# Raw weight pieces of the second gated layer placed in the retention's second raw buffer, the first two fetched in the retention's last turn

## The chip, the core and the metric

The program runs on one core of a Trainium2 chip. A core has TensorE (PE, with its weight loads shown apart as PEld), VectorE (DVE), ScalarE (ACT), GpSimd (POOL) and SyncE (SP, which only issues DMAs here). The metric is the device time of one execution in microseconds (us). Every engine runs its own list of instructions in order and waits on semaphores that other engines or DMAs raise.

## The reference, cut to what matters

Two layers are computed on an activation x of 2 sequences, 1024 positions, 256 features, all in float32. The first layer is a gated mixing with a recurrence, then a mixture of 16 experts. The second is what this case is about:

```
h = layernorm(x) * (1 + ca) + sa
q, k, v, g = rmsnorm(h) @ q_w, k_w, v_w, g_w          # 8 heads, 32 and 64 wide
o = chunk_retention(rope(q), rope(k), v)              # in order over the positions
h = (rmsnorm(o) * silu(g)) @ o_w + h
h = h + (silu(gate) * up) @ down_w                    # first gated layer, 256 -> 2 x 704 -> 256
x = x + ga * h
h = layernorm(x) * (1 + cb) + sb
gate, up = h @ ((wq_gate - 128) * s_gate), h @ ((wq_up - 128) * s_up)   # second gated layer
x = x + gb * ((silu(gate) * up) @ ((wq_down - 128) * s_down))           # its weights are int32 codes
```

## The kernel before

The kernel is written engine by engine; each phase gives five functions (sync, gpsimd, vector, scalar, tensor), and an engine's program is its functions of the three phases in a row: the opening (first layer), `retention` (the second layer's retention, 8 turns of 2 x 128 rows), and `gated_mlp`, which takes both gated layers of the second layer. Nothing is reordered by a scheduler: what stands first in a function is issued first. A phase hands a few of its first instructions to the phase ahead of it through `early` and `beyond` (`beyond(v, "norm")` puts the first norm of `gated_mlp` into the last turn of `retention`).

`gated_mlp` works in 8 items of 512 rows (4 of the first gated layer, "mlp", then 4 of the second, "ffn"), each in 6 steps of the hidden width. Step number `g` runs over all 48. In a step TensorE makes gate and up (`gate_up`), ScalarE the silu (`gate`) and the high half of the product (`hidden_high`), VectorE the product (`product`), GpSimd the low half (`hidden_low`), and TensorE two steps later the part of the down product (`down_from`). A product of two float32 operands is three matmuls of high and low halves (`product3`, L109). At step 3 of an item TensorE transposes the normed rows of the next item (`turn`, L1521), for which VectorE has made `mlp_xn` at step 2 (`norm`, L1354).

The weights of a gated layer are made ready while an earlier phase runs. The class `Cut` does it in 8 pieces: DMA into one of two raw buffers in turn (`load`, L1202), for the int32 codes the subtraction of 128 into `cut3_full` on VectorE (`scale`, L1210), the high half on ScalarE (`take_hi`, L1218), and the low half on VectorE (`take_lo`, L1223). The semaphore `lo` counts two clears of the raw buffers' last columns (`clear`, L1197) and then a piece for each `take_lo`; `load(t)` waits until `lo` is at least t + 1, and at least 2. The retention's `Cut` ("cut2") takes the first gated layer's weights, a piece a turn; its two raw buffers are `ret_cut2_raw0` and `ret_cut2_raw1`, the last one being the topmost memory of the phase. The second `Cut` ("cut3") takes the codes of the second gated layer during the first gated layer, at the steps `PIECES = (1, 4, 7, 9, 13, 15, 18, 20)`. Its raw buffers are memory of `gated_mlp`, which lies where buffers of the retention were.

On SyncE, `gated_mlp.sync` (L1289) first waits for the last output rows of the retention (`r`, L1845), then issues 9 small DMAs of scales (L1295 to L1299), and then the pieces. Piece 0 is used by VectorE at step 1 (`cut.scale`), ahead of the product of step 2 and the norm of the next item.

Of the kernel before, what the change touches and what calls it, by code (L numbers as in the profile page):

```python
# [20 lines left out]
I32 = mybir.dt.int32  # L21
# [5 lines left out]
P = 128  # L27
# [15 lines left out]
HC = (INTER + P - 1) // P  # L43
# [1185 lines left out]
def gated_mlp(nc, sem, a, bank, keep, m, kinds, out, spent, last):  # L1229
# [23 lines left out]
    m.add("s_in", [2, HC])  # L1253
    m.add("s_down", [D])
    m.add("ffn_gate", [B, D])
    cut = Cut(nc, sem, m, a, "cut3", "ffn", keep["w_ffn"], keep["w_ffn_down"], True)

    def signal(name, per_turn=1):
        used = Signal(spent[name].sem, per_turn)
# [13 lines left out]
    def quad(i): return slice(2 * (i % Q), 2 * (i % Q) + 2)  # L1273
    def x_of(i, s): return keep["x"][:, s, quad(i), :]
# [12 lines left out]
    def two(ap): return ap.rearrange("p (a d) -> p a d", d=D)  # L1287

    def sync(sp):  # L1289
        sp.wait_ge(last.outputs.sem, last.outputs.now(J - 1, B - 1))  # L1290
        last_rows = IW - (HC - 1) * RC
        for g in range(IG):
            for which in range(2):
                scales = a["s_ffn"][(2 * g + which) * IW:(2 * g + which + 1) * IW]
                sp.dma_start(m["s_in"][g * RC:(g + 1) * RC, which, 0:HC - 1],  # L1295
                             scales[0:(HC - 1) * RC].rearrange("(j p) -> p j", p=RC), allow_slow_non_contiguous=True).then_inc(ready, 16)
                at = which * RC + g * last_rows
                sp.dma_start(m["s_in"][at:at + last_rows, which, HC - 1:HC], scales[(HC - 1) * RC:IW].unsqueeze(1)).then_inc(ready, 16)
        sp.dma_start(m["s_down"][:], a["s_ffn_down"].partition_broadcast(P)).then_inc(ready, 16)  # L1299
        for t in range(cut.PIECES):  # L1300
            cut.load(sp, t)
        for q in range(Q):
            i = ITEMS - Q + q
            for s in range(B):
                sp.wait_ge(x_out.sem, x_out.now(i, s))
                sp.dma_start(out[s].rearrange("(j p) d -> p j d", p=P)[:, quad(i), :], x_of(i, s)).then_inc(stored, 16)
        sp.wait_ge(stored, 16 * B * Q)
# [32 lines left out]
    def vector(v, early=None):  # L1340
# [7 lines left out]
        def norm(i):  # L1348

            v.wait_ge(rstd.sem, rstd.now(i))  # L1350
            if i:
                v.wait_ge(xT.sem, xT.now(i - 1))
            if kind(i) == "mlp":
                nc.vector.tensor_tensor(m["xn"][:].rearrange("p (s j) d -> p s j d", s=B), keep["r2"][:, :, quad(i), :],  # L1354
                                        m["rstd"][:].rearrange("p (s j) -> p s j", s=B).unsqueeze(3).to_broadcast([P, B, 2, D]),
                                        ALU.mult).then_inc(xn.sem, 1)
            else:
                for n in range(2 * B):
                    last = nc.vector.tensor_scalar(m["xn"][:, n, :], x_of(i, n // 2)[:, n % 2, :], m["mv"][:, n, 0:1],
                                                   m["rstd"][:, n:n + 1], ALU.subtract, ALU.mult)  # L1360
                last.then_inc(xn.sem, 1)
# [48 lines left out]
        def add_to_x(i):  # L1410
# [6 lines left out]
            for s in range(B):  # L1417
                nc.vector.tensor_tensor(x_of(i, s), x_of(i, s), m["tmp"][s][:], ALU.add).then_inc(x_out.sem, 1)

        if early == "norm":  # L1420
            norm(0)
            return
        if early == "low":
            features_low(0)
            return
        cut.clear(v)
        for g in range(G):
            i, j = divmod(g, HC)
            if g == Q * HC:
# [142 lines left out]
def retention(nc, sem, a, bank, keep, m, slot_out, passed):  # L1572
# [24 lines left out]
    raws = [m.add("cut2_raw0", [HC * P])]  # L1597
# [4 lines left out]
    cut = Cut(nc, sem, m, a, "cut2", "mlp", keep["w_mlp"], keep["w_mlp_down"], False, raws)  # L1602
# [148 lines left out]
    def vector(v, beyond=None, k=None):  # L1751
        step = v_step

        def moments_of_x(t):
            v.wait_ge(added.sem, added.now(t))
            moments(nc, v, step, keep["spare"], [(m["stats"][s][:], m["mv"][s][:], x_of(t, s)) for s in slots], moment)
# [15 lines left out]
        def scaled(t):  # L1772
            if t == 0:
                v.wait_ge(passed.late_kept, 2 * B)
            v.wait_ge(moment.sem, moment.now(t, NS - 1))
            for s in slots:
                last = nc.vector.scalar_tensor_tensor(m["xn"][s][:], x_of(t, s), m["mv"][s][:, 0:1], keep["shift_scale"][:, s, 1, :],
                                                      ALU.subtract, ALU.mult)
            step(last)
# [12 lines left out]
        def features_low(t, s):  # L1792
            if t == 0:
                v.wait_ge(f_hi.sem, f_hi.now(0, NS - 1))
            low(t, s, flats(m["f"][s]), features_bank(t, s), f_hi, f_lo)

        def out_low(t, s):
            low(t, s, flats(m["oT"][s]), bk(s, 1)[:], oT_hi, oT_lo)

        def rope(t, s):  # L1800

            if s == 0:
                v.wait_ge(rope_in, t * 16 + 16)
            v.wait_ge(hrstd.sem, hrstd.now(t, s))
            v.wait_ge(qk.sem, qk.now(t, s))
            by = of_turn("hrstd", t, s)
            nc.vector.scalar_tensor_tensor(m["work"][s][:, 0, :], bk(s, 1)[:], by, m["rope"][:, 0, :], ALU.mult, ALU.mult)
            split = [x.rearrange("p (h c d) -> p h c d", c=2, d=DK // 2) for x in (m["work"][s][:, 1, :], bk(s, 1)[:], m["rope"][:, 1, :])]
            for c in range(2):
                last = nc.vector.scalar_tensor_tensor(split[0][:, :, c, :], split[1][:, :, 1 - c, :], by, split[2][:, :, c, :],  # L1810
                                                      ALU.mult, ALU.mult)
            last.then_inc(terms.sem, 1)

        def mask(t, s):
            v.wait_ge(scores.sem, scores.now(t, s))
            for h in (2, 3):
                last = nc.vector.tensor_tensor(score_view(m["work"][s])[:, :, h, :], by_head(bk(s, h)), m["causal"][:], ALU.mult)
            last.then_inc(copied_v.sem, 1)

        def add_to_state(t, s):  # L1820

            v.wait_ge(st_done.sem, st_done.now(t, s))
            step(nc.vector.tensor_tensor(m["kv"][s][:], bk(s, 1)[:], flat(m["state_mask"][:]), ALU.mult))
            for g in range(HG):
                last = nc.vector.scalar_tensor_tensor(m["state"][s][:, g, :], m["state"][s][:, g, :], m["state_gain"][:, g:g + 1],
                                                      m["kv"][s][:, g * 4 * DV:(g + 1) * 4 * DV], ALU.mult, ALU.add)
            last.then_inc(st_sum.sem, 1)

        def head_sums(t, s):
            v.wait_ge(square.sem, square.now(t, s))  # L1830
            nc.vector.tensor_reduce(m["hsum"][s][:], m["work"][s][:, 0, :].rearrange("p (h d) -> p h d", d=DV), AX.X,
                                    ALU.add).then_inc(hsum.sem, 1)

        def gated_out(t, s):
            v.wait_ge(hrms.sem, hrms.now(t, s))
            v.wait_ge(sgate.sem, sgate.now(t, s))
            heads = lambda x: x.rearrange("p (h d) -> p h d", d=DV)
            step(nc.vector.tensor_tensor(heads(m["on"][s][:]), heads(bk(s, 0)[:]),
                                         m["hrms"][s][:].unsqueeze(2).to_broadcast([P, H, DV]), ALU.mult))
            nc.vector.tensor_tensor(m["on"][s][:], m["on"][s][:], of_turn("sgate", t, s), ALU.mult).then_inc(on.sem, 1)  # L1840

        def add_to_h(t, s):

            v.wait_ge(proj.sem, proj.now(t, s))
            nc.vector.tensor_tensor(r2_of(t, s), bk(s, 1)[:, 0:D], r2_of(t, s), ALU.add).then_inc(r2_out.sem, 1)  # L1845
# [20 lines left out]
        for t in range(J):  # L1866
            ahead, norms = t + 1 < J, t + 2 < J
            for s in slots:
                mask(t, s)
            if ahead:  # L1870
                add_to_state(t, 0)
                for s in slots:
                    features_low(t + 1, s)
            cut.take_lo(v, t)
            if not ahead:
                beyond(v, "norm")
            head_sums(t, 0)
            if ahead:
                add_to_state(t, 1)
            head_sums(t, 1)  # L1880
            for s in slots:
                gated_out(t, s)
                if ahead:
                    rope(t + 1, s)
                elif s == 0:
                    beyond(v, "low")
            out_low(t, 0)
            if norms:
                moments_of_x(t + 2)
            out_low(t, 1)  # L1890
            if norms:
                scaled(t + 2)
            add_to_h(t, 0)
            if norms:
                modulated(t + 2)
            add_to_h(t, 1)
# [323 lines left out]
```

## Time and profile before

| | us |
|---|---|
| Three timed runs, median | 627.84 |
| lowest, highest | 627.0, 629.78 |
| The profiled execution's own time | 626.99 |
| its span, first to last instruction | 625.2 |

TensorE is busy in 89% of the span, VectorE in 62%, GpSimd in 46%, ScalarE in 42%. In the page's 40 equal slices of the span TensorE stands at 9 tenths or more in slices 29 to 39, from 438 us on, but for the last. In the views, L12 is line 12 of the kernel before, and a time is counted from the span's start. The retention's last turn lies at about 399 to 417 us, the gated layers from 410 us to the end. Such a page is read from the chain of waits: an engine's idle time matters only where that chain goes through it.

### The profile page before, as it was taken

Reading aid. Unit: us, or ns where it says so; the run is one execution under the profiler, and the core shown is the slowest. Engines: PE = TensorE matmul, PEld = TensorE weight load, DVE = VectorE, ACT = ScalarE, POOL = GpSimd, SP = SyncE. Lnnn points to the kernel's source line nnn. Section 1 sums busy time; section 2 is a strip of 40 time slices with the busy share of each in tenths; the row PEclk is TensorE's granted clock in tenths of the full one; section 3 lists DMA queues with packets and bytes.
Section 4 is the critical chain, followed back from the end, with each engine's and each line's share of the span. In section 5 each row is a group of like instructions: output and inputs, shape, how many; then the busy total and the mean of one; then the engine's idle time right before and its main releaser. Section 6 shows DMA issues by size and latency. Waiting matters only on the chain.

```text
span 625.2 us, 10049 instructions
## 1 busy us (share of the span) xinstructions
PE 553.5 (89%) x3360; PEld 469.1 (75%) x3360; DVE 385.5 (62%) x1086; ACT 260.9 (42%) x609; POOL 286.7 (46%) x337
## 2 busy tenths in 40 slices
PE   2887885654999999999999999987999999999996
PEld 2565774524888888888888888866888888888885
DVE  3826688850344665877877987652565586565532
ACT  1363422102666655555445444442444433333331
POOL 2202216671003686888889664423334334344422
PEclk9988997575999999999999999998999999999999
DMA  8959701133566732302211211002110200010111
GB/s 247 259 163 313 238 1 60 71 107 117 153 203 180 234 119 77 84 17 72 84 32 46 58 40 20 2 0 51 26 20 8 40 7 1 1 35 0 35 35 34
DMA packets 81234, 51.39 MB, mean 82 GB/s; under 512 B 52384, under 2 KB 77216, under 8 KB 81056
## 3 DMA queue, kind: packets, MB, share of 16 engines
q1 hardware_dynamic: 76496, 41.59, 24.2%
q0 software_dynamic: 3072, 8.39, 4.3%
q10 hardware_dynamic: 1616, 0.78, 0.5%
q8 instruction: 28, 0.46, 0.3%
q14 instruction: 22, 0.18, 0.1%
HBM read 32.12 MB, written 18.61 MB: 81 GB/s over the span
## 4 chain that ended last, share of the span: by engine, by line
PE 71%; DVE 11%; issue 7%; POOL 4%; ACT 3%; DMA 1%; SPq 1%; ACTq 1%; POOLq 0%; DVEq 0%
PE bank L109 42%; PE bank L1098 6%; PE bank L2045 4%; POOL slot_in L486 4%; PE bank L1111 3%; PE bank L2042 2%; PE bank L2031 2%; PE bank L1086 2%; PE bank L1998 2%; PE bank L1521 1%; PE bank L966 1%; PE bank L2023 1%; PE bank L1105 1%; PE bank L1092 1%; DVE x L628 1%
## 5 line engine op out<-in xcount | busy, mean ns | idle before, releaser
L1318 POOL TENSOR_TENSOR mlp_h_lo<-mlp_hid,mlp_h_hi 128x512 fp32r<-128x512 f32 (+1 forms) x48 | 64.2, 1336 | 131.1 <-ACT mlp_h_hi L1489 131.1
L1653 POOL DMA_INDIRECT ret_y<-slot_out,slot x32 | 33.2, 1037 | 59.6 <-DMA slot_out<-front_yout 51.8
L1489 ACT CAST mlp_h_hi<-mlp_hid 128x512 fp32r<-128x512 f32 (+1 forms) x48 | 29.8, 620 | 49.1 <-DVE mlp_hid L1392 28.8
L1394 DVE SCALAR_TENSOR_TENSOR mlp_hid<-bank,mlp_s_in,mlp_sil 128x512 f32<-128x512 f32 (+1 forms) x24 | 18.0, 751 | 42.4 <-ACT mlp_sil L1481 42.4
L768 DVE TENSOR_TENSOR front_e_hid<-front_e_silu,bank 128x96 f32<-128x96 f32 x47 | 11.9, 253 | 49.5 <-ACT front_e_silu L889 49.1
L1098 PE MATMUL bank<-w_exp,front_e_f 128*128 x188 | 42.0, 348 | 0.2
L109 PE MATMUL bank<-w_qkvg_hi,ret_f_hi 128*128 128x512 f32 x96 | 38.3, 399 | 0.0
L109 PE MATMUL bank<-w_qkvg_hi,ret_f_lo 128*128 128x512 f32 x96 | 37.5, 391 | 0.0
L1392 DVE TENSOR_TENSOR mlp_hid<-mlp_sil,bank 128x512 f32<-128x512 f32 (+1 forms) x24 | 16.4, 684 | 34.2 <-ACT mlp_sil L1481 34.1
L109 PE MATMUL bank<-w_qkvg_lo,ret_f_hi 128*128 128x512 f32 x96 | 37.4, 389 | 0.0
L109 PE MATMUL bank<-mlp_f_hi,w_mlp_hi 128*128 128x512 f32 x88 | 35.5, 404 | 0.8 <-DVE mlp_f_lo L1368 0.8
L486 POOL DMA_INDIRECT slot_in<-front_h,slot x32 | 31.7, 991 | 9.4 <-issue 9.4
L109 PE MATMUL bank<-mlp_f_hi,w_ffn_hi 128*128 128x512 f32 x88 | 35.2, 400 | 0.0
L109 PE MATMUL bank<-mlp_f_lo,w_mlp_hi 128*128 128x512 f32 x88 | 34.7, 395 | 0.0
L109 PE MATMUL bank<-mlp_f_lo,w_ffn_hi 128*128 128x512 f32 x88 | 34.5, 392 | 0.0
L109 PE MATMUL bank<-mlp_f_hi,w_mlp_lo 128*128 128x512 f32 x88 | 34.4, 391 | 0.0
L109 PE MATMUL bank<-mlp_f_hi,w_ffn_lo 128*128 128x512 f32 x88 | 34.3, 390 | 0.0
L1098 PEld LDWEIGHTS bank<-w_exp,front_e_f 128*128 128x128 f32 x188 | 31.0, 199 | 4.0 <-issue 3.6
L881 ACT COPY front_e_f<-bank 128x256 f32<-128x256 f32 x47 | 17.5, 372 | 36.4 <-PE bank L1086 29.8
L1481 ACT ACTIVATE mlp_sil<-bank,mlp_s_in 128x512 f32<-128x512 f32 (+1 forms) x24 | 16.5, 687 | 37.8 <-PE bank L109 37.8
L2045 PEld LDWEIGHTS bank<-ret_v,ret_work 128*128 128x128 f32 x256 | 31.1, 192 | 0.8
L1086 PE MATMUL bank<-ident,front_xin 128*128 128x128 f32 x94 | 19.1, 285 | 13.2 <-DMA front_xin<-slot_in 13.0
(280 smaller groups left out, 1699.9 us busy)
## 6 DMA issues: line engine op xcount, KB each, us to landing
slot_in<-front_zeros SPq DMA_DIRECT2D x1, 6016.0 KB, 20.8
front_xin<-slot_in SPq DMA_DIRECT2D x47, 128.0 KB, 2.3
slot_out<-front_yout SPq DMA_DIRECT2D x47, 128.0 KB, 2.3
ret_rope<-in_rope SPq DMA_DIRECT2D x8, 512.0 KB
x<-in_x SPq DMA_DIRECT2D x8, 256.0 KB, 8.5
out<-x SPq DMA_DIRECT2D x8, 256.0 KB, 2.3
w_exp<-in_w_gate SPq DMA_DIRECT2D x8, 192.0 KB, 4.0
w_exp<-in_w_up SPq DMA_DIRECT2D x8, 192.0 KB, 4.1
```

The source lines that it names most:

```text
L109: done = nc.tensor.matmul(out, lhs[x], rhs[y], start=(first and i == 0 and k == 0), stop=(last and i == n - 1 and k == 2), skip_group_chec ...
L486: nc.gpsimd.indirect_dma_start(slot_in, bass.IndirectOffsetOnAxis(ap=keep["slot"][:, k, t, b:b + 1], axis=0), m["h"][:, t, b, :], None).th ...
L881: nc.scalar.copy(flat(m["e_f"][i % 2][:]), EX(i)[:, 0:D]).then_inc(e_f.sem, 1)
L1086: last = nc.tensor.transpose(EX(i)[:, c * P:(c + 1) * P], m["xin"][i % AHEAD][:, c * P:(c + 1) * P], keep["ident"][:])
L1098: last = nc.tensor.matmul(GU(i)[:, 0:2 * FE], m["e_f"][i % 2][:, c, :], lay0["w_exp"][:, bass.ds(expert, 1), c * 2 * FE:(c + 1) * 2 * FE]. ...
L1111: nc.tensor.matmul(Y(i)[:, 0:D], m["e_h"][i % 2][0:FE, :], lay0["w_exp"][0:FE, bass.ds(expert, 1), EC:EW].rearrange("p e f -> p (e f)"), s ...
L1318: nc.gpsimd.tensor_tensor(m["h"][1][part, j, :], m["hid"][g % 2][part, :], f32(m["h"][0][part, j, :]), ALU.subtract).then_inc(h_lo.sem, 1)
L1394: nc.vector.scalar_tensor_tensor(hid, up, m["s_in"][part, 1, j:j + 1], sil, ALU.mult, ALU.mult).then_inc(prod.sem, 1)
L1481: nc.scalar.activation(m["sil"][g % 2][hidden(j), :], GU(g)[0][src, :], ACT.Silu, scale=1.0 if kind(i) == "mlp" else m["s_in"][src, 0, j:j ...
L1489: nc.scalar.copy(m["h"][0][hidden(j), j, :], m["hid"][g % 2][hidden(j), :]).then_inc(h_hi.sem, 1)
L1653: nc.gpsimd.indirect_dma_start(y_of(t)[:, k, b, :], None, slot_out[0:passed.pages_by(t) * P, :], bass.IndirectOffsetOnAxis(ap=keep["slot"] ...
L2045: last = nc.tensor.matmul(bk(s, 0)[:, n * DV:(n + 1) * DV], score_view(m["work"][s])[:, n // 4, n % 4, :], m["v"][s][:, n * DV:(n + 1) * D ...
```

## The change

The raw buffers of the second `Cut` are no longer memory of their own in `gated_mlp`. Both lie from the start of `ret_cut2_raw1` on: buffer 0 exactly on it, buffer 1 in the free memory behind it. The clears of their last columns, which VectorE did after the retention, ahead of the first product, now stand in the retention's last turn behind the two head sums, with a wait for the last `take_lo` of the retention's own `Cut`, which reads `ret_cut2_raw1`. SyncE issues pieces 0 and 1 ahead of its wait for the retention's last output rows; the other pieces keep their place behind the scales. Nothing is computed in another way.

```
-    cut = Cut(nc, sem, m, a, "cut3", "ffn", keep["w_ffn"], keep["w_ffn_down"], True)
+    raws = [m.over("ret_cut2_raw1", f"cut3_raw{n}", [HC * P], skip=4 * HC * P * n, dt=I32) for n in range(2)]
+    cut = Cut(nc, sem, m, a, "cut3", "ffn", keep["w_ffn"], keep["w_ffn_down"], True, raws)
...
     def sync(sp):
+        for t in range(2):
+            cut.load(sp, t)
         sp.wait_ge(last.outputs.sem, last.outputs.now(J - 1, B - 1))
...
-        for t in range(cut.PIECES):
+        for t in range(2, cut.PIECES):
             cut.load(sp, t)
...
+        if early == "clear":
+            cut.clear(v)
+            return
...
-        cut.clear(v)
         for g in range(G):
...
             head_sums(t, 1)
+            if not ahead:
+                v.wait_ge(cut.lo.sem, cut.done())
+                beyond(v, "clear")
             for s in slots:
                 gated_out(t, s)
```

The lists of VectorE and SyncE are the only ones that change; all else is equal but for the line numbers, which grow by 3 in `gated_mlp` and by 5 in `retention`.

VectorE before, from the last turn's head sums (`ret_hsum`) to the second product of the gated layer (`mlp_hid`):

```order
L1831 TENSOR_REDUCE ret_hsum<-ret_work 128x8 x2
L1838 TENSOR_TENSOR ret_on_59<-bank,ret_hrms 128x512
L1840 TENSOR_TENSOR ret_on_59<-ret_on_59,ret_sgate 128x512
L1368 SCALAR_TENSOR_TENSOR mlp_f_lo<-bank,norm,mlp_f_hi 128x512 x2
...
L1845 TENSOR_TENSOR r<-bank,r 128x256 x2
L1197 MEMSET mlp_cut_raw 128x128 x2
L1392 TENSOR_TENSOR mlp_hid_71<-mlp_sil_69,bank 128x512
L1392 TENSOR_TENSOR mlp_hid_72<-mlp_sil_70,bank 128x512
L1210 TENSOR_SCALAR mlp_cut_full<-mlp_cut_raw 128x512
```

VectorE of the changed kernel at the same place (raw buffers 0 and 1 bear the numbers 78 and 79):

```order
L1836 TENSOR_REDUCE ret_hsum<-ret_work 128x8 x2
L1197 MEMSET mlp_cut_raw_78 128x128
L1197 MEMSET mlp_cut_raw_79 128x128
L1843 TENSOR_TENSOR ret_on_59<-bank,ret_hrms 128x512
L1845 TENSOR_TENSOR ret_on_59<-ret_on_59,ret_sgate 128x512
L1371 SCALAR_TENSOR_TENSOR mlp_f_lo<-bank,norm,mlp_f_hi 128x512 x2
...
L1850 TENSOR_TENSOR r<-bank,r 128x256 x2
L1395 TENSOR_TENSOR mlp_hid_71<-mlp_sil_69,bank 128x512
L1395 TENSOR_TENSOR mlp_hid_72<-mlp_sil_70,bank 128x512
L1210 TENSOR_SCALAR mlp_cut_full<-mlp_cut_raw_78 128x512
```

The two clears have moved from behind the last output rows `r` to the place between the head sums and the normed heads `ret_on`.

SyncE before, from the last piece of the first gated layer's weights on:

```order
L1202 DMA ret_cut_raw<-in_w_mlp_down 32x4x32
L1295 DMA mlp_s_in<-in_s_ffn 64x5x1
L1298 DMA mlp_s_in<-in_s_ffn 32x1
...
L1299 DMA mlp_s_down<-in_s_ffn_down 128x256
L1202 DMA mlp_cut_raw<-in_w_ffn 128x2x64 x8
L1202 DMA mlp_cut_raw<-in_w_ffn 128x2x48
```

SyncE of the changed kernel at the same place:

```order
L1202 DMA ret_cut_raw<-in_w_mlp_down 32x4x32
L1202 DMA mlp_cut_raw_78<-in_w_ffn 128x2x64 x4
L1202 DMA mlp_cut_raw_79<-in_w_ffn 128x2x64 x4
L1298 DMA mlp_s_in<-in_s_ffn 64x5x1
L1301 DMA mlp_s_in<-in_s_ffn 32x1
...
L1302 DMA mlp_s_down<-in_s_ffn_down 128x256
L1202 DMA mlp_cut_raw_78<-in_w_ffn 128x2x48
```

The eight DMAs of pieces 0 and 1 have moved ahead of the nine of the scales.

## Rows read from the trace of the kernel before

**Rows 1.** Chain of waits, 396 to 440 us: start us, us, what.

```profile
406.83 0.04 DVE ret_hsum L1831
...
407.43 0.69 DVE ret_on L1838
...
408.75 1.41 DVE mlp_f_lo L1368 x2
...
410.30 2.99 PE bank L109 x12
...
424.87 4.04 DMA mlp_cut_raw<-in_w_ffn
...
431.22 1.23 DVE mlp_xn L1354
...
432.50 1.97 PE bank L1521 x8
```

**Rows 2.** Timeline of PE: start us, us, instruction, idle before and its releaser.

```profile
432.50 1.97 PE L1521 MATMUL bank<-ident,mlp_xn 128*128 128x128 f32 x8 [4.57 <-DVE mlp_xn L1354]
```

**Rows 3.** Timeline of DVE, the same columns.

```profile
417.26 0.31 DVE L1197 MEMSET mlp_cut_raw<- 128x128 int32 x2
417.49 0.63 DVE L1392 TENSOR_TENSOR mlp_hid<-mlp_sil,bank 128x512 f32<-128x512 f32 x1
420.89 0.69 DVE L1392 TENSOR_TENSOR mlp_hid<-mlp_sil,bank 128x512 f32<-128x512 f32 x1 [2.78 <-ACT mlp_sil L1481]
429.01 0.43 DVE L1210 TENSOR_SCALAR mlp_cut_full<-mlp_cut_raw 128x512 f32<-128x512 int32 x1 [7.43 <-DMA mlp_cut_raw<-in_w_ffn]
432.36 1.76 DVE L1223 TENSOR_TENSOR w_ffn_lo<-mlp_cut_full,w_ffn_hi 128x512 fp32r<-128x512 f32 x1
443.40 0.69 DVE L1223 TENSOR_TENSOR w_ffn_lo<-mlp_cut_full,w_ffn_hi 128x512 fp32r<-128x512 f32 x1
454.67 0.42 DVE L1210 TENSOR_SCALAR mlp_cut_full<-mlp_cut_raw 128x512 f32<-128x512 int32 x1
```

**Rows 4.** Waits of DVE and SP's DMA queue, whole span: us, times, longest us.

```profile
DVE mlp_cut_full L1210 <- DMA mlp_cut_raw<-in_w_ffn: 7.4, 1, 7.4
...
SPq L1295 <- DVE r L1845: 37.4, 1, 37.4
```

**Rows 5.** Timeline of SP's DMA issues.

```profile
417.32 0.60 SPq L1295 DMA_DIRECT2D mlp_s_in<-in_s_ffn  x1
417.95 0.61 SPq L1298 DMA_DIRECT2D mlp_s_in<-in_s_ffn  x1
...
422.94 39.45 SPq L1202 DMA_DIRECT2D mlp_cut_raw<-in_w_ffn  x23
```

**Rows 6.** Chain of waits of the whole span.

```profile
434.47 24.60 PE bank L109 x138
459.07 0.87 PE bank L1521 x8
459.94 24.10 PE bank L109 x138
```

**Rows 7.** Stretches: us, busy by engine, PEclk, DMA share, GB/s.

```profile
410.00:427.90 17.90, 17.60 (x100) 15.25 (x100) 5.09 (x11) 4.60 (x14) 3.75 (x4) 1.00 0.19 29
...
432.50:434.12 1.62, 1.62 (x9) 1.62 (x9) 1.62 (x2) 0.00 (x0) 1.07 (x1) 0.50 0.00 0
...
459.07:484.04 24.97, 24.97 (x148) 21.84 (x147) 14.94 (x21) 11.00 (x24) 9.95 (x9) 1.00 0.10 17
```

**Rows 8.** Timeline of POOL.

```profile
407.87 1.64 POOL L1685 TENSOR_TENSOR ret_hrms<-ret_heps,neg_half 128x8 f32<-128x8 f32 x1
...
423.85 1.01 POOL L1329 TENSOR_TENSOR mlp_rstd<-mlp_ve,neg_half 128x4 f32<-128x4 f32 x1
432.04 1.53 POOL L1318 TENSOR_TENSOR mlp_h_lo<-mlp_hid,mlp_h_hi 128x512 fp32r<-128x512 f32 x1 [7.18 <-ACT mlp_h_hi L1489]
```

**Rows 9.** Timeline of ACT.

```profile
421.62 0.62 ACT L1489 CAST mlp_h_hi<-mlp_hid 128x512 fp32r<-128x512 f32 x1 [0.75 <-DVE mlp_hid L1392]
```

## The prediction

> **What bounds the kernel now.** I read the slices of TensorE first, then the chain of waits around the border between the retention and the gated layers, where the change lies. The reader is to see there that the chain, which otherwise runs on TensorE, leaves it: from the last turn's head sums on VectorE through the low half of the first features to the first gate and up matmuls at 410.30 us, and then through a DMA of raw codes that lands at 424.87 + 4.04 = 428.91, the subtraction of 128 at 429.01, the norm of the next item at 431.22, to the transposes at 432.50 [rows 1, 3]. The timeline of TensorE gives the price of that detour at its end: 4.57 us idle ahead of the transposes, released by `mlp_xn` [rows 2]. The timeline of VectorE gives its beginning: the product of step 1 ends at 420.89 + 0.69 = 421.58, and then the engine stands still for 7.43 us until the codes are there [rows 3]. All that is queued behind the subtraction waits with it: on ScalarE the high half of the piece and behind it the silu of step 2, on VectorE the product of step 2 and the norm, on TensorE the transposes.
>
> Why the codes are late is on SyncE. It has nothing to do for 37.4 us before the last output rows of the retention [rows 4], then issues the scales from 417.32 on, one each 0.63 us, and the first piece only from 422.94 on [rows 5].
>
> **The change, part by part.**
>
> *The stall.* Pieces 0 and 1 are issued as soon as the two clears are done, which now follow the head sums of 406.83. I put that at about 407.7. Eight DMAs at 0.63 us end at 412.7. The slowest landing on the chain took 4.04 us [rows 1], so piece 0 (four DMAs) is there by 407.7 + 2.5 + 4.0 = 414.2 and piece 1 by 416.8. VectorE wants piece 0 at 421.58. Even with twice that landing time the codes are early. The 9 DMAs of the scales and all later pieces keep their order behind the retention's last rows; eight issues fewer stand ahead of piece 2, and the scales are first read at step 2 of the next item.
>
> What is late next, then? From the start of the subtraction to the end of the norm the trace has 429.01 to 431.22 + 1.23 = 432.45, 3.44 us [rows 1, 3]. From 421.6 on that gives 425.0, but two other things come in: ScalarE does the high half of step 1 until 421.62 + 0.62 = 422.24 [rows 9], 0.2 us behind the moment at which it could take the piece, and the norm needs the root on GpSimd, which ends at 423.85 + 1.01 = 424.86 [rows 8]. So the norm ends at about 424.9 + 1.2 = 426.1. TensorE gets to the transposes at 432.50 - 4.57 = 427.93. A slack of 1.8 us is left: the whole 4.57 us go. The same shape occurs without a stall one item later: a subtraction at 454.67 in the same step of the item [rows 3], with TensorE going into its transposes without a pause [rows 6].
>
> *The clock behind the stall.* TensorE restarts at a granted clock of 0.50 (the 1.2 GHz level), where it had 1.00 (2.4 GHz) before the pause and 1.00 in the next item [rows 7]. The transposes take 1.97 us in place of 0.87, and the 138 matmuls behind them 24.60 in place of 24.10 [rows 1, 6]: 1.10 + 0.50 = 1.60 us. I count them as gained, because the pauses that remain in the last turn, all ahead of 410.30, left the granted clock at 1.00 in 410 to 427.9. The Trainium skill, "TensorE: Matmul & The Clock Gate", Part 1, says that "the default state is throttled, and activity releases the throttle"; by it the slow stretch belongs to the pause and goes with it, 6.17 us in all, and without it, were the slow stretch a matter of the item, 4.57 us would be all. The rows of the next item, at full clock throughout, agree with the rule.
>
> *The clears.* They and their wait now stand between the head sums and the normed heads, and the chain goes through just these [rows 1]. Two clears cost 417.49 - 417.26 = 0.23 us from the start of the first to the start of the next instruction [rows 3]. The wait is for an instruction that VectorE itself ended earlier in the turn, so it costs an issue at most. Everything behind is on the path: the normed heads, the low half, TensorE's start at 410.30, and from there TensorE is unbroken until 427.93. So 0.23 us is paid in full. Bounds: below, nothing, if TensorE makes it up (it idles there anyway, and the release might come from the transposes' side); not under nothing, since the 0.23 us freed at 417.26 lies off the path: TensorE is unbroken there, and VectorE idles for 2.78 us ahead of its next product [rows 3]. Above, the head norm on GpSimd that runs from 407.87 for 1.64 us [rows 8]: were VectorE's clears to wait for it, the next instruction would start at 409.5 and not at 407.43 [rows 1], 2.1 us. I take 0.23, the row of the operation itself.
>
> A rule bears on that upper bound. The nearest rows that show VectorE held by GpSimd are the two low halves of 128x512: 1.76 us beside GpSimd's 1.53 us, and 0.69 alone [rows 3, 8]; that stretch of 2.5 would make the clears 0.6. The Trainium skill, "SBUF — State Buffer", Who interferes with whom, says that an instruction of VectorE with at most one SBUF input, outside the two-port modes, does not contend with GpSimd; a clear has no input, so by the rule the price would stay 0.23, and by the rows' stretch it would be 0.6; no row of before has a clear beside GpSimd.
>
> *The memory.* Buffers move within SBUF; no instruction gets another shape. I take nothing for it.
>
> **The sum.** 4.57 + 1.60 - 0.23 = 5.94 us. TensorE has no pause in the next item (24.97 us busy in a stretch of 24.97 [rows 7]), and the slices show it so from there to the end, so the gain passes on whole. Against the profiled execution: 626.99 - 5.9 = 621.1, with a span of 619.3. The median of the three runs is 0.85 above that execution and would give 621.9. I start from the middle, 627.4, and predict 621.5.
>
> **Rivals.**
>
> *The norm becomes the next wait.* Its slack is 1.8 us, and it stands beside GpSimd's root and low half, with a row that shows a stretch of 1.07 us there. Two such stretches, or a silu that is late as well, leave TensorE a pause; at 2 us, with the clock kept, the gain is 2.57 + 1.60 - 0.23 = 3.9 and the time 623.5. Against it stands the next item, where everything fits.
>
> *The last turn gets longer.* The clears cost 2.1 us behind GpSimd: 4.57 + 1.60 - 2.1 = 4.1, 623.3. The pause before 410.30 would then be long enough that the clock might fall there instead, for another 1.6: 624.9. For it speaks only that GpSimd is busy at that moment.
>
> *The transfer is not what is late.* The profile names the codes as releaser from a semaphore; if the engines at 421.6 were held by something else that ends at the same time, such as VectorE's own next instructions not being at hand, the stall stays, and the clears are paid: 0.23 to 2.1 us slower, 627.6 to 629.5. It decides if the subtraction still starts at 427 us or later. Against it: the landing at 428.91 and the start at 429.01 stand 0.10 us apart, and of the eight subtractions this is the only one that waits for a DMA [rows 4]. That the loads do not start early, because SyncE is held, ends there too without the cost; rows 4 speak against it.
>
> **How the numbers follow.** My forecast has 0.80, the late norm 0.09, the longer turn 0.06, the transfer that is not late 0.05. The forecast's own range is 620.5 to 622.8, from the base (626.99 to 627.84) and the clears (0 to 0.6). To hold 8 in 10 against noise in the runs (they lay 2.8 us apart) and toward the first two rivals I take 619.8 to 624.2. A measurement can tell about 0.5%, 3.1 us, from no change: the forecast and most of the first two rivals lie beyond it, so faster 0.87, within 0.09, slower 0.04 (the upper end of the third rival and noise).
>
> **What the changed profile would show.** Right: eight issues of pieces 0 and 1 from about 407.7, the clears behind the head sums with 0.2 to 0.3 us between their start and the normed heads, the subtraction at about 421.6 to 422 with no DMA as releaser, the norm's end before 426.5, transposes at about 428.1 without a pause and in about 0.9 us, the next ones 24.97 us later, a granted clock of 1.00 from 410 on, a span of 619.3. Wrong: a pause of TensorE over 0.5 us ahead of those transposes (the norm), the first gate matmul later than 410.9 (the clears), a subtraction still at 429.

## The result and the profile after

The changed kernel takes 621.99 us in the median of 7 runs (616.59 to 624.83) against 627.84 of the kernel before in 7 runs beside it (626.44 to 630.99). The ratio is 0.9899 with a 95% interval of 0.9863 to 0.9936: 6.3 us shorter, somewhere from 4.0 to 8.6. The prediction was 621.5 in 619.8 to 624.2.

The profiled execution took 619.48 us. Its span:

```profile
span 617.7 us, 10049 instructions
```

That is 7.5 us under the span of before, and not all of it is the change's. The chain of waits of the changed kernel around the border, which answers to [rows 1] (start us, us, what):

```profile
396.00 1.43 DVE ret_work L1822 x4
...
403.65 0.04 DVE ret_hsum L1836
...
404.31 0.30 DVE mlp_cut_raw L1197 x2
404.61 0.56 DVE ret_on L1843
...
405.80 1.41 DVE mlp_f_lo L1371 x2
...
407.35 4.58 PE bank L109 x12
...
412.37 14.16 PE bank L109 x84
426.53 0.87 PE bank L1526 x8
```

Three things are to be seen. First, no DMA and no issue of SyncE is left on the chain behind 407.35; TensorE goes from the last output rows straight into the next item's transposes. Second, the clears are on the chain. Third, the twelve first gate and up matmuls take 4.58 us, where the profile of before had 2.99 [rows 1]. The last turn's scores (`ret_work`, the row at 396.00) stood at 399.18 in the execution of before: 3.18 us of the 7.5 were gained ahead of them, in code that is the same in both kernels. The row of before is:

```profile
399.18 1.44 DVE ret_work L1817 x4
```

From there to the end of the span it is 226.02 us before and 221.70 after: 4.32 us. I call this the stretch from the scores on, and use it below, since it leaves out what varies ahead of it.

VectorE and GpSimd of the changed kernel, by time, which answer to [rows 3] and [rows 8]:

```profile
404.31 0.30 DVE L1197 MEMSET mlp_cut_raw<- 128x128 int32 x2
404.53 0.63 DVE L1843 TENSOR_TENSOR ret_on<-bank,ret_hrms 128x512 f32<-128x512 f32 x1
...
419.31 0.69 DVE L1395 TENSOR_TENSOR mlp_hid<-mlp_sil,bank 128x512 f32<-128x512 f32 x1 [2.78 <-ACT mlp_sil L1486]
419.91 0.42 DVE L1210 TENSOR_SCALAR mlp_cut_full<-mlp_cut_raw 128x512 f32<-128x512 int32 x1
...
423.30 2.30 DVE L1357 TENSOR_TENSOR mlp_xn<-r,mlp_rstd 128x1024 f32<-128x1024 f32 x1 [0.91 <-POOL mlp_rstd L1332]
```

```profile
404.41 0.20 POOL L1689 TENSOR_TENSOR ret_heps<-ret_hsum,head_eps 128x8 f32<-128x8 f32 x1 [0.66 <-DVE ret_hsum L1836]
...
423.23 1.28 POOL L1321 TENSOR_TENSOR mlp_h_lo<-mlp_hid,mlp_h_hi 128x512 fp32r<-128x512 f32 x1
```

The subtraction at 419.91 follows its product at once, with no wait; before, there were 7.43 us [rows 3]. SyncE's DMA issues (SPq) show why, beside [rows 5]:

```profile
404.64 5.14 SPq L1202 DMA_DIRECT2D mlp_cut_raw<-in_w_ffn  x8
415.96 0.62 SPq L1298 DMA_DIRECT2D mlp_s_in<-in_s_ffn  x1
...
426.23 12.85 SPq L1202 DMA_DIRECT2D mlp_cut_raw<-in_w_ffn  x12
```

Pieces 0 and 1 are issued by 409.8, ten microseconds ahead of their first reader. The granted clock by stretches of the changed kernel (us, busy time of the engines, PEclk, DMA share, GB/s):

```profile
403.00:407.35 4.35, 1.52 (x12) 1.07 (x11) 3.67 (x8) 2.45 (x4) 2.60 (x3) 1.00 0.16 27
407.35:411.93 4.58, 4.58 (x14) 3.61 (x15) 1.75 (x3) 0.00 (x0) 0.00 (x0) 0.63 0.47 89
411.93:426.53 14.60, 14.60 (x91) 12.99 (x89) 7.09 (x10) 6.66 (x17) 5.02 (x5) 1.00 0.09 11
```

In the twelve matmuls the clock is 0.63 in the mean: most of the time it stood at the lower level, 1.2 GHz, after a stretch in which TensorE had been busy for 1.52 of 4.35 us. TensorE's pause in that stretch, ahead of the transposes of the first normed heads (`ret_on`), has grown by the clears. Here it is before, and then in the changed kernel, with the next item's transposes behind it, which come without a pause:

```profile
408.89 0.66 PE L1998 MATMUL bank<-ident,ret_on 128*128 128x128 f32 x4 [1.85 <-DVE ret_on L1840]
```

```profile
405.94 0.66 PE L2006 MATMUL bank<-ident,ret_on 128*128 128x128 f32 x4 [2.08 <-DVE ret_on L1845]
...
426.37 1.03 PE L1526 MATMUL bank<-ident,mlp_xn 128*128 128x128 f32 x8
```

Behind the twelve matmuls the clock stays full, and the next item is 0.5 us shorter than in [rows 6]:

```profile
427.40 24.12 PE bank L109 x138
451.52 0.88 PE bank L1526 x8
```

So the slow stretch behind the stall is gone, and a slow stretch ahead of it has come. Whether the change brought that one was the open question.

### The profile page after: what moved, and what is told of

Read it like the earlier page. It is cut to its first block, busy times and chain, and to the rows that moved or that the text cites. A ratio compares the mean times of both kernels' runs of the same rounds, so it can differ in the third digit from the quotient of the medians.

```text
span 617.7 us, 10049 instructions
## 1 busy us (share of the span) xinstructions
PE 550.0 (89%) x3360; PEld 466.5 (76%) x3360; DVE 385.6 (62%) x1086; ACT 261.2 (42%) x609; POOL 286.1 (46%) x337
## 4 chain that ended last, share of the span: by engine, by line
PE 73%; DVE 12%; issue 6%; POOL 4%; ACT 3%; DMA 2%; POOLq 0%; DVEq 0%; SPq 0%; ACTq 0%
PE bank L109 45%; PE bank L1098 6%; PE bank L2053 4%; POOL slot_in L486 4%; PE bank L1111 3%; PE bank L2050 2%; PE bank L2039 2%; PE bank L1086 2%; PE bank L2006 2%; DMA front_wmod<-in_wmod 1%; PE bank L1526 1%; PE bank L2031 1%; PE bank L1105 1%; DVE front_h L645 1%; DVE front_centred L640 1%
```

## Experiments

The theory: pieces 0 and 1 were late because of their place on SyncE, and the stall with its slow clock behind it was all of the gain. The rivals: the memory or the place of the clears does it; early fetching is needed; and, for the first gate matmuls, that the change lowers the clock there or that chance does.

**Loads back behind the scales (e1_loads_back).** The changed kernel, without its new place on SyncE.

```
     def sync(sp):
-        for t in range(2):
-            cut.load(sp, t)
...
-        for t in range(2, cut.PIECES):
+        for t in range(cut.PIECES):
```

> The changed kernel with pieces 0 and 1 issued behind the scales again; the memory and the early clears stay. If the codes were what was late, the stall is back: the subtraction at step 1 waits some 7 us for a DMA, TensorE idles 4.3 to 4.6 us ahead of the next item's transposes, and the time is that of before plus the clears, 627.5 to 629. If something else in the change made it faster (the memory, the place of the clears), the time stays near 622 and TensorE does not idle there.

Measured: 628.82 us, ratio to before 1.0012 (0.9985 to 1.0038). VectorE and TensorE by time:

```profile
432.51 0.43 DVE L1210 TENSOR_SCALAR mlp_cut_full<-mlp_cut_raw 128x512 f32<-128x512 int32 x1 [7.67 <-DMA mlp_cut_raw<-in_w_ffn]
```

```profile
436.00 1.97 PE L1524 MATMUL bank<-ident,mlp_xn 128*128 128x128 f32 x8 [4.58 <-DVE mlp_xn L1355]
```

The stall is back to a hundredth of [rows 2] and the gain is gone. Memory and clears alone gain nothing. The first twelve gate and up matmuls are slow here too, 5.42 us at a clock of 0.52, and no transfer runs beside them (a DMA share of 0.00), so the transfers that the change starts there aren't needed for that:

```profile
411.38:416.80 5.42, 5.42 (x14) 4.21 (x15) 1.74 (x3) 0.32 (x1) 0.00 (x0) 0.52 0.00 0
```

**Ahead of the scales only (e2_only_ahead_of_scales).** The kernel before; memory, clears and the wait for the retention's rows stay.

```
         sp.wait_ge(last.outputs.sem, last.outputs.now(J - 1, B - 1))
+        for t in range(2):
+            cut.load(sp, t)
         last_rows = IW - (HC - 1) * RC
...
-        for t in range(cut.PIECES):
+        for t in range(2, cut.PIECES):
```

> The kernel before with one edit on SyncE: pieces 0 and 1 ahead of the nine scales, still behind the retention's last rows; memory and clears as before. Piece 0's four issues run from about 417.3 in the trace of before and land by 423.9 at the latest, 5 us earlier; the subtraction then ends at 424.3, the norm 3 us later at 427.3, while TensorE gets to the transposes at 427.9. Theory: the scales ahead in the queue were the cause, so all of the 4.57 + 1.60 = 6.2 us are had without the clears' 0.23: 621 to 622. Rival: the codes must be fetched in the retention's turn; then a pause of TensorE of 1 us or more stays and the time is 623 or more.

Measured: 622.57 us, ratio 0.9918 (0.9893 to 0.9944). SyncE, then VectorE, GpSimd and TensorE by time:

```profile
416.18 5.16 SPq L1202 DMA_DIRECT2D mlp_cut_raw<-in_w_ffn  x8
```

```profile
420.56 0.43 DVE L1210 TENSOR_SCALAR mlp_cut_full<-mlp_cut_raw 128x512 f32<-128x512 int32 x1 [0.45 <-DMA mlp_cut_raw<-in_w_ffn]
...
423.42 1.23 DVE L1356 TENSOR_TENSOR mlp_xn<-r,mlp_rstd 128x1024 f32<-128x1024 f32 x1 [0.56 <-POOL mlp_rstd L1331]
```

```profile
423.59 2.20 POOL L1320 TENSOR_TENSOR mlp_h_lo<-mlp_hid,mlp_h_hi 128x512 fp32r<-128x512 f32 x1 [0.20 <-ACT mlp_h_hi L1491]
```

```profile
426.28 1.03 PE L1523 MATMUL bank<-ident,mlp_xn 128*128 128x128 f32 x8
```

The subtraction still waits 0.45 us for its DMA, but the norm ends at 424.65 and TensorE enters the transposes at 426.28 without a pause. Two lines on SyncE take the whole stall away; the new memory and the early clears aren't needed for it. The rival falls. The time lies 0.6 above the upper end of what was expected. The first gate matmuls can account for that: they took 4.54 us in this profile and not 2.99, in a kernel with no clears in the turn.

**Clears where VectorE waits (e3_clears_in_gap).**

```
             head_sums(t, 0)
             if ahead:
                 add_to_state(t, 1)
+            else:
+                v.wait_ge(cut.lo.sem, cut.done())
+                beyond(v, "clear")
             head_sums(t, 1)
-            if not ahead:
-                v.wait_ge(cut.lo.sem, cut.done())
-                beyond(v, "clear")
```

> The changed kernel with the clears between the two head sums of the last turn, where VectorE waits 1.89 us for ScalarE's squares. Theory: the clears then cost nothing, the pause of TensorE ahead of the normed heads' transposes is 1.85 us again and not 2.08, its first gate matmuls come 0.2 us earlier, counted from the last turn's scores; TensorE's clock stays full through the first gate matmuls (2.99 us for twelve, not 4.58), if the longer pause was what lowered it, and the time is 0.2 to 1.8 us under the changed kernel's. Rival: the clock's fall depends on chance from execution to execution; then it may fall here too, and the gain is 0.2.

Measured: 622.65 us, ratio 0.9915 (0.9883 to 0.9947). TensorE by time, and the chain of waits:

```profile
409.09 0.66 PE L2006 MATMUL bank<-ident,ret_on 128*128 128x128 f32 x4 [1.85 <-DVE ret_on L1845]
```

```profile
410.50 4.58 PE bank L109 x12
```

The clears are free here: the first gate matmul comes 410.50 - 399.37 = 11.13 us behind the scores (399.37 in this profile), 11.35 in the changed kernel, 11.12 before. That part held. The other did not: the clock fell behind a pause of 1.85 us as well, which is the rival that was named.

**The changed kernel again (e4_changed_again, a3_changed_again, a4_changed_again).**

> The changed kernel once more, for a second profile. From the last turn's scores on it should repeat: clears 0.2 us, no stall, the next item's transposes without a pause. If the fall of the clock ahead of the first gate matmuls (4.58 us for twelve in place of 2.99) comes from the pause of 2.08 us, it is here again; if it is chance, it may be missing, and the stretch from the last turn's scores to the end is 1.6 us shorter. What lies ahead of the last turn varies by some us from execution to execution in untouched code.

> The changed kernel a third time, for the clock at the first gate matmuls behind a pause of 2.08 us. In the profiles so far the twelve took 4.5 us or more behind 2.08 us (3 of 3) and 2.99, 3.01, 3.97, 4.54 and 4.58 behind 1.85 us. If the change makes the fall surer, 4.5 us or more here; if it is chance alone, 3.0 to 4.6 as behind the shorter pause.

> As the run before it: 4.5 us or more for the twelve gate matmuls if the change makes the fall surer, anything from 3.0 on if it is chance.

Measured: 622.37 us in 6 runs, ratio 0.9908 (0.9872 to 0.9944); the two others, one execution each, 622.35 and 623.02. TensorE and the chain of the first of the three:

```profile
410.63 1.12 PE L2006 MATMUL bank<-ident,ret_on 128*128 128x128 f32 x4 [2.08 <-DVE ret_on L1845]
```

```profile
412.04 5.28 PE bank L109 x12
```

The clock fell in all three, 5.28, 5.32 and 4.58 us for the twelve; in the first two it was down already in the transposes ahead of them (1.12 us and not 0.66). No stall in any.

**The kernel before again (b1_before_again, b2_before_again, b3_before_again).**

> The kernel before, once more, for its clock ahead of the first gate matmuls. In its first profile the twelve matmuls took 2.99 us at full clock; in five profiles of the changed kernel and its variants 4.54 to 5.42 us. If the fall comes with the last turn's pauses in any version, by the moment at which the pause meets the clock's control, it is here in most executions (4.5 us or more). If the change brings it, the twelve take 3.0 us here again.

> As the run before it: twelve gate matmuls in 4.5 us or more if the fall of the clock is not of the change, 3.0 us if it is.

> The kernel before a fourth time: 3.0 to 4.6 us for the twelve gate matmuls, by chance; the stretch from the last turn's scores to the end is 226.0 us plus what the twelve take over 2.99.

Measured, one execution each: 624.7, 629.82 and 626.95 us. The chain of waits of the first, and a line each of the others:

```profile
406.26 3.01 PE bank L109 x12
...
428.83 1.97 PE bank L1521 x8
430.80 26.02 PE bank L109 x138
```

```profile
410.59 3.97 PE bank L109 x12
```

```profile
409.29 4.03 PE bank L109 x12
```

Neither expectation of the first two came out pure: the twelve take 3.01, 3.97 and 4.03 us, so the clock falls in the kernel before too, in some executions and for less. And the slow stretch behind the stall, 24.60 us for 138 matmuls in [rows 6], took 26.02 here: the profile on which the prediction was made was a mild one in both places. The third's stretch was expected at 226.0 plus what the twelve take over 2.99, 227.04, and is 227.03. By the same sum the first two would have 226.0 and 227.0; they have 227.87 and 228.63, over that by what the clock behind the stall took (1.4 and 1.5 us more than in [rows 6]) and by a longer stall (0.42 and 0.13 us).

**Pauses filled (e5_pauses_filled).** On the version ahead of the scales only:

```
                 beyond(pe, "turn")
+                for n in range(14):
+                    nc.tensor.transpose(bk(0, 1)[:, 0:P], keep["ident"][:], keep["ident"][:])
...
                 out_turned(t, s)
+                if not ahead and s == 0:
+                    for n in range(6):
+                        nc.tensor.transpose(bk(0, 0)[:, 0:P], keep["ident"][:], keep["ident"][:])
```

> The version with pieces 0 and 1 ahead of the scales only, plus 20 transposes of the identity whose results nobody reads: 14 in TensorE's pause of 1.85 us ahead of the last turn's first normed heads, 6 in the one of 0.75 us behind these. Theory: the pauses lower the clock, so with them filled the granted clock stays at 1.00, the twelve gate matmuls take 3.0 us, and the time is 1.5 to 2.3 us under that version's (622.6): 620.3 to 621.1. Rival: the fall is not of these pauses, the clock falls all the same and the time is 622.6 or more, the more so if the transposes push the path.

Measured: 621.05 us, ratio 0.9886 (0.9842 to 0.993). Stretches ahead of the twelve matmuls and with them:

```profile
406.80:410.87 4.07, 3.65 (x32) 3.20 (x31) 3.44 (x6) 2.42 (x4) 2.55 (x3) 1.00 0.00 0
410.87:413.84 2.97, 2.97 (x14) 2.44 (x15) 1.74 (x3) 0.00 (x0) 0.00 (x0) 1.00 0.00 0
```

With TensorE busy for 3.65 of the 4.07 us ahead, the clock stays at 1.00 and the twelve take 2.97 us. The stretch from the scores on is 619.6 - 399.74 = 219.86 against 221.44 without the filling: 1.58 us, as expected from one profile each. The timed runs of this version alone would not have told it (622.57 and 621.05, with intervals that overlap).

**Seven clears (e7_seven_clears).** Five more ahead of the two.

```
                 v.wait_ge(cut.lo.sem, cut.done())
+                for n in range(HC - 1):
+                    nc.vector.memset(raws[1][:, n * P:(n + 1) * P], 0)
                 beyond(v, "clear")
```

> The changed kernel with five more clears of 128 columns ahead of the two, in the same place, in raw memory that the first DMAs overwrite. Theory: the place is on the path, 0.11 us each: from the second head sum's start to the start of the normed heads 0.88 us become 1.45, and TensorE's first gate matmul comes 0.57 us later, counted from the last turn's scores. Rival: the path has slack there and the first gate matmul moves by less than 0.2 us.

Measured: 623.92 us in one execution. VectorE by time:

```profile
406.63 0.69 DVE L1836 TENSOR_REDUCE ret_hsum<-ret_work 128x8 f32<-128x512 f32 x1 [1.89 <-ACT ret_work L1979]
407.30 0.73 DVE L1889 MEMSET ret_cut_raw<- 128x128 f32 x5
408.00 0.30 DVE L1197 MEMSET mlp_cut_raw<- 128x128 int32 x2
408.22 0.63 DVE L1843 TENSOR_TENSOR ret_on<-bank,ret_hrms 128x512 f32<-128x512 f32 x1
```

The normed heads start 1.59 us behind the head sums (0.88 in the changed kernel) and the first gate matmul 12.05 us behind the scores (11.35): 0.70 us for five clears, on the path one for one. The rival falls; a clear costs 0.14 us here and not 0.11. The pause of TensorE is 2.78 us, and the clock fell behind it (5.36 us for the twelve).

**Both, for the fastest version (e8_gap_and_filled).** The clears between the head sums and the pauses filled, with the edits shown above, on the changed kernel.

> The changed kernel with the clears between the two head sums and TensorE's two pauses in the last turn filled by 14 and 6 transposes nobody reads. Theory: no stall, no clears on the path, no fall of the clock: from the last turn's scores to the span's end 219.9 us, as in the filled version of the kernel before with pieces 0 and 1 ahead of the scales, against 221.7 and 222.4 in the changed kernel's two profiles; the time is 620 to 621.5. Rival: fetching in the retention's turn is worth something by itself; then it is over 0.5 us shorter than 219.9.

Measured: 620.55 us, ratio 0.9866 (0.9825 to 0.9907). The chain:

```profile
409.64 2.99 PE bank L109 x12
```

Its stretch from the scores on is 618.5 - 398.51 = 219.99, within 0.13 us of the 219.86 of the version without early fetching. The rival falls. It is the fastest version tried; that it beats the changed kernel by about 2 us is shown by the stretch (the changed kernel's four lie between 221.70 and 222.52), not by its own timed runs. Taken together, the 12 timed runs of the two filled versions have a mean of 620.2 us, and the 19 of the two versions with the same pauses unfilled (e2, e3) 622.2.

The stretch from the scores to the end, and its parts, in all profiles (us; the first pause is TensorE's ahead of the transposes of the first normed heads; the last two columns are TensorE's pause ahead of the next item's transposes, and these with the 138 matmuls behind):

| kernel | stretch | first pause | twelve matmuls | stall | transposes + 138 |
|---|---|---|---|---|---|
| before | 226.02 | 1.85 | 2.99 | 4.57 | 26.57 |
| before, b1 | 227.87 | 1.85 | 3.01 | 4.99 | 27.99 |
| before, b2 | 228.63 | 1.85 | 3.97 | 4.70 | 28.05 |
| before, b3 | 227.03 | 1.85 | 4.03 | 4.39 | 26.68 |
| changed | 221.70 | 2.08 | 4.58 | 0 | 24.99 |
| changed, e4 | 222.42 | 2.08 | 5.28 | 0 | 24.99 |
| changed, a3 | 222.52 | 2.08 | 5.32 | 0 | 24.99 |
| changed, a4 | 221.81 | 2.08 | 4.58 | 0 | 24.99 |
| loads back, e1 | 229.48 | 2.08 | 5.42 | 4.58 | 27.31 |
| ahead of scales, e2 | 221.44 | 1.85 | 4.54 | 0 | 24.99 |
| clears in gap, e3 | 221.53 | 1.85 | 4.58 | 0 | 25.00 |
| seven clears, e7 | 223.21 | 2.78 | 5.36 | 0 | 24.99 |
| e2 filled, e5 | 219.86 | 0.32 | 2.97 | 0 | 25.00 |
| e3 filled, e8 | 219.99 | 0.32 | 2.99 | 0 | 25.00 |

## Why the prediction was right, and where it was wrong

*The stall* came as predicted. The issues start 0.33 us behind the clears' start, the subtraction waits for nothing, the 4.57 us go whole. Moving the loads alone takes the stall away and putting them back alone brings it back, so this is shown.

*What is late next* was right in its verdict and too generous in its slack. The prediction had the norm end 1.8 us ahead of TensorE. It began 0.07 us behind GpSimd's low half, took 2.30 us and not 1.23, ended at 425.60, and TensorE came at 426.37: 0.77 us of slack. In e2 the norm began 0.17 us ahead of the low half; there the norm took 1.23 us, and the low half 2.20 in place of 1.28. In all nine profiles without a stall the one that began second was the slow one: the norm in seven, the low half in two (e2 and e5). This was the first rival's mechanism, and its stretch of 1.07 did occur, once; it would have needed to occur twice.

*The clears* cost 0.22 to 0.23 us on the path, by the first gate matmul's distance from the scores (11.35 against 11.12 and 11.13), and the extra five confirm that the path has no slack there. The rule of the Trainium skill, "SBUF — State Buffer", Who interferes with whom, was weighed for them: a clear does not contend with GpSimd. The trace agrees: the two took 0.30 us with GpSimd's head norm beginning at 404.41, and 0.31 alone [rows 3]. The norm above is the other side of that section, which says that an instruction of VectorE with two SBUF inputs contends with a GpSimd instruction that reads SBUF: the rows agree, with 2.30 us for the norm that began behind one, and 2.20 us for the GpSimd instruction where the norm began first.

*The clock behind the stall* holds as a mechanism: the transposes and the 138 matmuls take 24.99 or 25.00 us in all nine profiles without a stall and 26.57 to 28.05 in all five with one. As a term of the sum it is the step that failed, and in two places. The prediction took 1.60 us from the one profile of before; the four have 1.58, 3.00, 3.06 and 1.69 (the last column less 24.99), 2.33 in the mean. And it counted them as gained in full, with nothing given back ahead, "because the pauses that remain in the last turn, all ahead of 410.30, left the granted clock at 1.00 in 410 to 427.9". They did so in two of four executions of before and in none of the changed kernel. The twelve matmuls take 3.50 us in the mean of before's four, 4.94 in the changed kernel's four: 1.44 us are given back there. The second rival named this place and this price, 1.6 us, but under a condition that did not come, clears that cost 2.1 us. What it needed was much less.

*The sum*, then: 4.66 + 2.33 - 0.23 - 1.44 = 5.3 us by the means, where the stretch fell from 227.39 to 222.11, 5.28 us. The prediction said 4.57 + 1.60 - 0.23 = 5.94. Two clock terms, both left at the value of one execution, were off by 0.7 and 1.4 us against each other, and the forecast of 621.5 owes its closeness in part to that luck. By the single pair of profiles the stretch fell by 4.32 us only.

What stays open is whether the clears make the fall of the clock surer. Behind a pause of 1.85 us the twelve took 2.99, 3.01, 3.97, 4.03, 4.54 and 4.58 us; behind 2.08 us 4.58, 4.58, 5.28, 5.32 and 5.42. That looks like an effect of 0.23 us more, over a microsecond in the mean, and the two runs for which this was written down ahead, a3 and a4, speak for it rather than against it: 5.32 us lies above the 3.0 to 4.6 expected of chance, 4.58 fits both. But e2 and e3 have the shorter pause and the worse clock of that group, and the timed runs of e3 (622.65) and the changed kernel (621.99 and 622.37) don't differ. That the pauses do it rests on two filled profiles of two without a fall, where the same pauses unfilled had one in four of six, and on the timed runs of both versions together. That the 0.23 us do is not shown.

## What to carry to other kernels

A late transfer may simply stand behind others that nobody waits for yet: look at what its queue issued just ahead of it before giving it new memory or an earlier phase; here the order of two loads and nine small ones was worth the whole stall. An instruction moved into an earlier phase belongs into that phase's own waits, not merely ahead of them: the same clears cost 0.23 us or nothing, one instruction apart. And where the clock's slow stretches are terms of a sum, one profile isn't enough; measure from a common row near the change to the end, in several executions.

## What the runs showed of the hardware

Behind pauses of TensorE of 1.85 and 0.75 us, with four transposes between them (0.66 us at full clock), the granted clock fell in four of six profiles; where the first pause was 2.08 us or more it fell in six of six, to 0.52 in the mean of e1's twelve matmuls. Where it fell, the twelve matmuls took 1.0 to 2.4 us more than at full clock, at the same place in the program. With twenty transposes without a use in the pauses, 1.69 us of work in the first and 0.82 in the second, it did not fall in either of two profiles. Of a VectorE norm and a GpSimd product that met within 0.2 us of each other, the one that began second took about a microsecond more. And executions lie up to 5.6 us apart (the scores at 395.13 to 400.68) in a stretch that no change touched, so that profiles of two kernels should not be compared by their spans.
